# First weights prepared in pieces through eight attention tiles, matrix copies behind the last exponential, norm scales in two parts

## The edit

VectorE's work on the first weights is cut into pieces that stand between the row maxima of steps 24 to 31. The rounding of the weights is split (a first pass from step 29 on, the rest in step 30), with the second and third pass of each matrix now writing bf16, and the low-rank parts use fused operations. The groups of transposes are in a new order: the five of the low-rank path in tile 30, four small ones in tile 31, and the eight of the two matrices behind tile 31. The norm scales of tiles 0 to 27 are computed in the last attention steps, and those of tiles 28 to 31 inside the feed-forward block; the end of the feed-forward block is treated alike, with tiles 28 to 31 inside the block after it. Later uses of the same chain count two turns more (not shown).

```diff
@@ -129,8 +129,13 @@
 def layer_norm_scales(nc, dve, m, sqrt_turn, lo=0, hi=TILES):
-    stats, lnw, rstd, nmr = m.stats[:, lo:hi, :], m.lnw[:, :, lo:hi], m.rstd[:, lo:hi], m.nmr[:, lo:hi]
+    layer_norm_variances(nc, dve, m, sqrt_turn, lo, hi)
+    layer_norm_factors(nc, dve, m, sqrt_turn, lo, hi)
+def layer_norm_variances(nc, dve, m, sqrt_turn, lo, hi):
+    stats, lnw = m.stats[:, lo:hi, :], m.lnw[:, :, lo:hi]
     me, ve, mo, vo = (stats[:, :, k] for k in (1, 2, 4, 5))
     c = Chain(dve, m.ln_steps)
     c.n = LN_STEPS * (sqrt_turn - 1)
@@ -140,6 +145,12 @@
     c.link(nc.vector.tensor_tensor(lnw[:, 3, :], ve, vo, ALU.add))
     c.link(nc.vector.scalar_tensor_tensor(lnw[:, 4, :], lnw[:, 3, :], 1.0 / D, lnw[:, 2, :], ALU.mult, ALU.add))
+def layer_norm_factors(nc, dve, m, sqrt_turn, lo, hi):
+    lnw, rstd, nmr = m.lnw[:, :, lo:hi], m.rstd[:, lo:hi], m.nmr[:, lo:hi]
+    c = Chain(dve, m.ln_steps)
+    c.n = LN_STEPS * (sqrt_turn - 1) + LN_VAR
     dve.wait_ge(m.ln_sqrt, sqrt_turn)
     c.link(nc.vector.reciprocal(rstd, lnw[:, 5, :]))
@@ -151,6 +162,7 @@
 LN_STEPS = 11
+LATE = TILES - TB
 LN_VAR = 5
@@ -407,14 +419,59 @@
                 if k == 3:
                     nc.vector.bn_stats(stats[:, t.n, :], x_sb[:, t.n, :]).then_inc(att_steps, 1)
+            def prepare_weights(t, n):
+                if t == TILES - 8 and n in (1, 2, 3, NM):
+                    at = (1, 2, 3, NM).index(n)
+                    wts.row_sums(weights, 0, 2 * at, 2 * at + 2)
+                if t in (TILES - 7, TILES - 6) and n == 2:
+                    wts.row_sums(weights, 1, t - (TILES - 7), t - (TILES - 7) + 1)
+                if t in (TILES - 7, TILES - 6) and n == NM:
+                    wts.row_scales(weights, t - (TILES - 7))
+                if t == TILES - 5 and n == 1:
+                    wts.rank_parts(weights)
+                if t == TILES - 5 and n == 3:
+                    wts.v_scale(weights)
+                if t == TILES - 4 and n == 1:
+                    dve.wait_ge(rot_steps, ROT_STEPS * TILES)
+                    wts.v_square(weights)
+                if t == TILES - 4 and n == 3:
+                    wts.v_parts(weights)
+                if t == TILES - 4 and n == NM:
+                    wts.picks(weights)
+                if t == TILES - 3 and n in (1, 2):
+                    wts.magic(weights, 0, 4 * n - 4, 4 * n)
+                if t == TILES - 3 and n == 3:
+                    wts.last_parts(weights)
+                if t == TILES - 3 and n == NM:
+                    wts.magic(weights, 1, 0, DC)
+                if t == TILES - 2 and n == 1:
+                    dve.wait_ge(turned_ready, TILES)
+                    dve.wait_ge(hi_ready, TILES)
+                    dve.wait_ge(lo_ready, TILES)
+                    wts.ternary(weights, 0)
+                if t == TILES - 2 and n == NM:
+                    wts.ternary(weights, 1)
+                if t == TILES - 1 and n == 1:
+                    wts.low_parts(weights)
+                if t == TILES - 1 and n == NM:
+                    dve.wait_ge(att_steps, ATT_STEPS * LATE)
+                    layer_norm_variances(nc, dve, m, 3, 0, LATE)
+                if t == TILES and n == 0:
+                    wts.hidden_bound(weights)
             def step(t):
                 for n in range(NM + 1):
+                    if isinstance(t.it, int):
+                        prepare_weights(t.n, n)
                     if n == TURN_OUT and t.plus(-1).inside():
                         turn_out(t.plus(-1))
                     if n == TURN_PARTS and t.plus(5).inside():
                         turn_parts(t.plus(5))
                     if n == MAX_LOW and t.plus(1).inside():
                         max_low(t.plus(1))
+                    if isinstance(t.it, int) and t.n == TILES and n == ADD_OUT[1]:
+                        layer_norm_factors(nc, dve, m, 3, 0, LATE)
                     for k in range(2):
                         if n == ADD_OUT[k] and t.plus(-1).inside():
                             add_out(t.plus(-1), 3 * k)
@@ -429,25 +486,8 @@
                     dve.wait_ge(cmax_all, 2)
                     key_scales(1, B)
-                if isinstance(t.it, int) and t.n == TILES - 3:
-                    wts.row_scales(weights, 0)
-                    wts.row_scales(weights, 1)
-                if isinstance(t.it, int) and t.n == TILES - 2:
-                    wts.small_parts(weights)
-                if isinstance(t.it, int) and t.n == TILES - 1:
-                    dve.wait_ge(turned_ready, TILES)
-                    dve.wait_ge(hi_ready, TILES)
-                    dve.wait_ge(lo_ready, TILES)
-                    dve.wait_ge(rot_steps, ROT_STEPS * TILES)
-                    wts.ternary(weights, 0)
-                    wts.ternary(weights, 1)
-                    wts.low_parts(weights)
             steps(dve, step, TILES, RB, AHEAD, 1)
-            dve.wait_ge(att_steps, ATT_STEPS * TILES)
-            layer_norm_scales(nc, dve, m, 3)
-            wts.hidden_bound(weights)
         @block.gpsimd
         def _(pool):
@@ -588,15 +628,16 @@
                         load_v(t.plus(3))
                     if t.inside():
                         exps(t, e)
-                    if isinstance(t.it, int) and t.n == TILES - 1 and e == WEIGHTS_AT:
+                    if isinstance(t.it, int) and t.n == TILES - 2 and e == LOW_AT:
                         for written in scr_written:
                             act.wait_ge(written, 16 * TH * TILES // 2)
                         wts.turns.scalar(act, 0, wts.LOW)
+                    if isinstance(t.it, int) and t.n == TILES - 1 and e == SMALL_AT:
+                        wts.turns.scalar(act, wts.LOW, wts.SMALL)
             steps(act, step, TILES, RB, AHEAD, 1)
-            wts.turns.scalar(act, wts.LOW, wts.LOW + 4)
-            layer_norm_roots(nc, act, m, 3)
-            wts.turns.scalar(act, wts.LOW + 4)
+            layer_norm_roots(nc, act, m, 3, 0, LATE)
+            wts.turns.scalar(act, wts.SMALL)
         @block.tensor
         def _(pe):
@@ -677,11 +718,15 @@
                         exp_unit(t, e)
                     if isinstance(t.it, int) and t.n == SCALES_STEP and e == NE - 1:
                         spread_max(1, B)
-                    if isinstance(t.it, int) and t.n == TILES - 1 and e == WEIGHTS_AT:
+                    if isinstance(t.it, int) and t.n == TILES - 2 and e == LOW_AT:
                         pe.wait_ge(max_done, NM * TILES)
                         wts.turns.tensor(pe, 0, wts.LOW)
+                    if isinstance(t.it, int) and t.n == TILES - 1 and e == SMALL_AT:
+                        wts.turns.tensor(pe, wts.LOW, wts.SMALL)
+                    if isinstance(t.it, int) and t.n == TILES and e == 0:
+                        wts.turns.tensor(pe, wts.SMALL, wts.FC)
             steps(pe, step, TILES, RB, AHEAD, 1)
-            wts.turns.tensor(pe, wts.LOW)
+            wts.turns.tensor(pe, wts.FC)
 def rope_tables():
@@ -762,7 +807,7 @@
         self.v_sq = spare[0]
         self.low_full = spare[1]
         self.uT = sb("uT", [RANK, HID])
-        self.low_part = sb("low_part", [P, 3, HID], BF16)
+        self.low_part = sb("low_part", [P, 2, HID], BF16)
         self.loaded = {k: m.sem(f"w_{k}_loaded") for k in ("fc", "pj", "u", "v", "gates")}
         self.vec = m.sem("w_vec")
         self.ready = {}
@@ -782,30 +827,38 @@
             sp.dma_start(self.gw_raw[32 * k:32 * k + NH], A[f"L1_xattn_{name}gate_w"].rearrange("h (k d) -> h k d", d=D)).then_inc(loaded["gates"], 16)
             sp.dma_start(m.gate_bias[32 * k:32 * k + NH], A[f"L1_xattn_{name}gate_b"].unsqueeze(1)).then_inc(loaded["gates"], 16)
+    def row_sums(self, c, which, lo, hi):
+        nc, raw, size = self.nc, (self.fc_raw, self.pj_raw)[which], self.sizes[which]
+        if lo == 0:
+            c.eng.wait_ge(self.loaded[("fc", "pj")[which]], 16)
+        c.mark(nc.vector.tensor_reduce(size[:, 0, lo:hi], raw[:, lo:hi, :], AX.X, ALU.add, apply_absolute_value=True))
     def row_scales(self, c, which):
         nc, raw, size = self.nc, (self.fc_raw, self.pj_raw)[which], self.sizes[which]
-        c.eng.wait_ge(self.loaded[("fc", "pj")[which]], 16)
-        c.link(nc.vector.tensor_reduce(size[:, 0, :], raw[:], AX.X, ALU.add, apply_absolute_value=True))
+        c.sync()
         c.link(nc.vector.tensor_scalar(size[:, 1, :], size[:, 0, :], 1.0 / raw.shape[2], 1e-5, ALU.mult, ALU.max))
         self.ready["scales", which] = c.link(nc.vector.reciprocal(size[:, 2, :], size[:, 1, :]))
+    def magic(self, c, which, lo, hi):
+        nc, raw, size = self.nc, (self.fc_raw, self.pj_raw)[which], self.sizes[which]
+        for b in range(lo, hi):
+            c.mark(nc.vector.tensor_scalar(raw[:, b, :], raw[:, b, :], size[:, 2, b:b + 1], MAGIC, ALU.mult, ALU.add))
     def ternary(self, c, which):
-        nc, raw, size, tern = self.nc, (self.fc_raw, self.pj_raw)[which], self.sizes[which], self.tern[which]
```

(99 more changed lines are left out.)

## What the kernel has to compute

```python
def _layernorm(x, axis=-1, eps=1e-05):
    m = jnp.mean(x, axis=axis, keepdims=True)
    v = jnp.var(x, axis=axis, keepdims=True)
    return (x - m) / jnp.sqrt(v + eps)
...
    def _L0_ffn_ref(x, fast_b, w_fc, w_proj, u, v, gate):
        def _bitlinear(x, w_latent):
            scale = jax.lax.stop_gradient(jnp.clip(jnp.mean(jnp.abs(w_latent), axis=1, keepdims=True), 1e-05, None))
            tern = jnp.clip(jnp.round(w_latent / scale), -1.0, 1.0)
            w = w_latent + jax.lax.stop_gradient(tern - w_latent)
            return x @ (w * scale).T
        h = _bitlinear(x, w_fc) + gate * (x @ v.T @ fast_b.T @ u.T)
        r = jnp.maximum(h, 0.0)
        return _bitlinear(r * r, w_proj)
...
    x = x + _L0_xattn_ref(_layernorm(x, axis=-1), ctx_1024, ctx_1024)
    x = x + _L0_ffn_ref(_layernorm(x, axis=-1), L0_ffn_fast_b, L0_ffn_w_fc, L0_ffn_w_proj, L0_ffn_u, L0_ffn_v, L0_ffn_gate)
    x = x + _L1_xattn_ref(_layernorm(x, axis=-1), ctx_1024, ctx_1024, L1_xattn_igate_w, ...)
    x = x + _L1_ffn_ref(_layernorm(x, axis=-1), L1_ffn_clip_x, L1_ffn_clip_down, L1_ffn_w_gate, ...)
```

## Baseline

| | us |
|---|---|
| median of 3 runs | 1061.38 (1060.31 to 1062.08) |
| time of the profiled execution | 1066.06 |
| its span | 1064.3 |
| busy PE / DVE / ACT / POOL | 845.2 / 807.7 / 666.6 / 383.2 |
| mean granted TensorE clock, share of full | 0.908 |

### Its profile

The page is one execution under the profiler, slowest core; times in us unless marked ns, Lnnn a source line. Parts: engine busy times, 40 slices in busy tenths (PEclk is TensorE's granted clock), DMA queues, the critical chain, the costliest instruction groups (busy, mean ns, idle before and its releaser), DMA issues. The chain is left out here.

```text
span 1064.3 us, 19816 instructions
## 1 busy us (share of the span) xinstructions
PE 845.2 (79%) x6132; PEld 499.4 (47%) x6132; DVE 807.7 (76%) x1528; ACT 666.6 (63%) x1217; POOL 383.2 (36%) x362
## 2 busy tenths in 40 slices
PE   0379999999999985689899869489999997447756
PEld 0235545454445543245555644267666665312223
DVE  6757787877777877378878764747888888969978
ACT  4148787878787664467565345666555556368784
POOL 4455757566666210145445310063333331000000
PEclk9959999999999997699999979679898988769979
DMA  9436343434343400000000020000000000000013
GB/s 318 117 93 144 75 103 80 95 82 94 85 90 87 82 2 1 1 1 1 1 0 1 1 87 7 3 1 1 2 1 1 0 1 1 1 0 1 0 40 118
DMA packets 103493, 48.41 MB, mean 45 GB/s; under 512 B 75384, under 2 KB 98552, under 8 KB 103432
## 3 DMA queue, kind: packets, MB, share of 16 engines
q1 hardware_dynamic: 37384, 43.46, 14.0%
q10 hardware_dynamic: 66048, 4.20, 3.9%
HBM read 34.26 MB, written 12.58 MB: 44 GB/s over the span
## 5 line engine op out<-in xcount | busy, mean ns | idle before, releaser
L571 ACT ACTIVATE probs<-ps_exp,tile_scale 128x512 f32<-128x512 f32 x320 | 210.9, 679 | 84.2 <-PE ps_exp L646 79.1
L386 DVE TENSOR_REDUCE rowmax<-ps_max 128x2 f32<-128x256 f32 (+3 forms) x256 | 201.7, 810 | 27.1 <-PE ps_max L628 25.8
L627 PE MATMUL ps_max<-ks,qs 66*128 66x384 f16 (+3 forms) x512 | 131.8, 313 | 45.8 <-DMA qs<-zeros 26.3
L645 PE MATMUL ps_exp<-qs,ks 66*128 66x384 f16 (+3 forms) x512 | 135.9, 309 | 16.0 <-ACT probs L571 15.6
L1092 POOL TENSOR_TENSOR square<-relu 128x512 f32<-128x512 f32 x64 | 77.1, 1207 | 107.2 <-ACT relu L1060 102.2
L1612 ACT ACTIVATE gate_sb<-c_g,a_t 128x128 f32<-128x128 f32 x256 | 72.9, 368 | 62.2 <-PE c_g L1806 58.5
L628 PE MATMUL ps_max<-mask_qk,ident 128*128 128x128 bf16 x512 | 104.9, 227 | 0.0
L646 PE MATMUL ps_exp<-mask_kq,ident 128*128 128x128 bf16 x512 | 98.1, 223 | 0.0
L645 PEld LDWEIGHTS ps_exp<-qs,ks 66*128 66x128 f16 x512 | 50.7, 99 | 99.0 <-issue 41.8
L659 PE MATMUL ps_out<-probs,vs 128*32 128x512 f32 (+3 forms) x1024 | 91.4, 452 | 2.6 <-issue 1.5
L1796 PE MATMUL c_s<-q_diag,c_xT 128*128 128x512 f32 x128 | 76.2, 680 | 18.3 <-DVE pair L1654 14.2
(11 more groups left out here) (351 smaller groups left out, 1924.2 us busy)
## 6 DMA issues: line engine op xcount, KB each, us to landing
scratch<-parts SPq DMA_DIRECT2D x128, 64.0 KB, 2.4
qs<-scratch SPq DMA_DIRECT2D x64, 128.0 KB
ks<-scratch SPq DMA_DIRECT2D x64, 128.0 KB
c_sb<-in_ctx SPq DMA_DIRECT2D x8, 512.0 KB, 8.7
x_sb<-in_x SPq DMA_DIRECT2D x8, 512.0 KB, 8.8
vs<-in_ctx ACTq DMA_DIRECT2D x32, 128.0 KB, 3.3
out<-x_sb SPq DMA_DIRECT2D x8, 512.0 KB, 2.9
qs<-maxparts SPq DMA_DIRECT2D x64, 4.0 KB, 1.7
```

The lines of the kernel that those rows point to most:

```text
L386: nc.vector.tensor_reduce(rowmax[:, t.slot2, :].rearrange("p (g i) -> p g i", i=QB)[:, 2 * h:2 * h + 2, i], ps_max[n % 2][:, :, 0:P * (i + ...
L571: nc.scalar.activation(probs[:, prob_slot(t, e), :], ps_exp[e % 2][:], ACT.Exp, scale=tile_scale[:, t.slot:t.slot + 1]).then_inc(exp_done, 1)
L627: nc.tensor.matmul(o, qs[:, t.slot, g, P * i:P * (i + 1)], ks[:, t.slot, g, 0:P * (i + 1)], start=True, stop=False)
L645: nc.tensor.matmul(o, ks[:, t.slot, g, P * j:P * (j + 1)], qs[:, t.slot, g, P * j:POS], start=True, stop=False)
```

## A guess before measuring

TensorE and ScalarE were taken to pace the attention tiles, and a serial VectorE and ScalarE chain to bound the stage's end. Savings of 12.4 + 1.5 + 2.6 = 16.5 us gave 1045 us, range 1038 to 1053.

## Timing with the edit

The kernel now needs 0.62% less time.

The changed kernel took 1058.26 us (median of 20 runs, 1051.93 to 1065.89) against 1064.21 us of the kernel before in the same number of runs. The ratio is 0.9938, 95% interval 0.9916 to 0.9959: 0.6% faster, where 1.6% had been forecast. (The ratio is an estimate from the runs of both kernels and not the quotient of the two medians, which is 0.9944; so are the ratios further down.) The profiled execution took 1058.18 us.

A forecast was written before the change was run, and what follows sets the result against it.

The forecast's parts named there:

- The gap behind the last exponential: From the last exponential to the next block's first normalization: 18.8 us shrinks to 6.4 us, which removes 12.4 us.
- The attention tiles: In the attention tiles, with row sums no longer one lump: last exponential a net 1.5 us sooner, after losses from moved work.
- a wait of 2.48 us: In the attention tiles: the row sums in one lump held exponentials back by 2.48 us, which the change would end.
- strongest rival: Pieces between maxima stall TensorE 1.5 us in all eight tiles, last tile's turns cost 4: 1064 us; no separate chance given.
- The third part of the rival: After the attention tiles: a lower clock later takes 3 us, part of the 1064 us case.
- The next stage boundary: At the feed-forward block's end: scales between 614.64 and 618.25 shrink to the block entry, 2.6 us less net of late scales.
- a shorter idle gap keeps the clock up: After the attention end: the shorter idle gap may also keep TensorE's clock up; not counted in the sum.

## Afterwards

### Why the prediction was wrong: the tail gave what was forecast, the attention tiles took most of it back

The kernel got 6.0 us faster by the medians (7.8 by the two profiled spans) and not 16.5, because the weight preparation that was moved into the last eight attention tiles made those tiles 8.7 us longer, where a net gain of 1.5 us had been forecast.

**The gap behind the last exponential: right.** It was forecast to fall from 18.8 to 6.4 us, because only the table load, a square root and eight matrix copies stay there. It fell to 5.8: 1.28 for the table, 0.3 for the root, 8 copies of 0.52 us, and the block entry. The forecast's own terms (1.28, 0.3, 4.1 and 0.5) add up to 6.2 and not to 6.4, a slip of 0.2 us; the rest of the difference is the block entry, 0.3 us instead of 0.5, and a small overlap of the copies. The gain of 13.0 us is full. The last tile's transpose, sum and statistics fit beside the copies, as forecast.

**The attention tiles: wrong, and this decided the result.** The forecast put the net effect on the last exponential at 1.5 us sooner. It came 9.5 us later (417.20 instead of 407.71 us), 8.7 of them added between the last exponential of tile 23 and that of tile 31. That term was an estimate whose only row was a wait of 2.48 us before two exponentials, put down to the row sums; the losses that it set against this were never sized. Three amounts make up the 8.7 us:

- 6.3 us lost to the pieces of the weight preparation on VectorE among the row maxima. In tiles 24 to 26 of the kernel before, TensorE was busy 9.7 us of 10.5, and in tiles 27 to 29 it was busy 9.56 of 9.72. It takes its matmuls in the order of its program: when a maximum is late, the scores for the next maximum wait, and the scores for the exponentials behind them. Weight loads waiting for row maxima rose from 2.2 us in tiles 24 to 29 to 9.3, TensorE's largest wait there, and the six tiles took 6.3 us longer. With the row sums and the first rounding pass left out, 4.9 of the 6.3 us went away and those waits fell to 3.5 us.
- 5.4 us lost to the four small groups of transposes in tile 31. In the kernel before they stood behind the last exponential. In the tile they keep TensorE from the scores, and ScalarE made no exponential from 408.7 to 413.7 us. With them back behind the last exponential, tile 31 took 8.49 us instead of 13.93, while the gap behind it grew by 1.9 us.
- 3.0 us gained in tiles 30 and 31, the gain that the forecast had in mind. With the small groups back behind the last exponential, the two tiles took 22.5 us; before they took 25.4, with the row sums as one lump (2.28 and 2.29 us on VectorE) in tile 30. No run put the lump back by itself, so that this gain is the lump's is read from the traces.

With the pieces and the small groups both taken away the eight tiles took 85.97 us, as the kernel before did (85.98). The forecast had this outcome as its strongest rival, 16 us against its own sum (1.5 us in each of eight tiles and 4 us for the transposes in the last tile). Against that sum, 10.2 us came (8.7 lost where 1.5 was to be gained), about 1 us in each of six full tiles and 5.4 for the small groups. The third part of the rival, 3 us for a lower clock later on, did not come.

**The clock is part of both losses.** In tile 26 of the changed kernel the granted clock fell to half, 1.2 of 2.4 GHz, after TensorE had waited for two maxima in a row (0.60 and 0.59 us); it fell again behind the transposes of the low-rank path in tile 30, and was at half from 408.8 to 418.9 us, while the small groups were transposed and to the end of tile 31. In tile 26 the length went with it: 10.96 us at full clock (pieces left out), 12.54 at a mean of 0.86, and 15.68 at 0.67 in the kernel with the small groups moved back, whose work up to tile 30 and whose waits for maxima (9.3 us) are those of the changed kernel. The Trainium skill's page "TensorE: Matmul & The Clock Gate", section "What's actually happening", says that activity holds the clock at its upper level and that the idle engine falls back to the lower. The trace agrees on the two levels, as 384-column matmuls went from 0.33 to 0.53 us; but here the clock fell in a stretch in which TensorE's matmuls never paused for longer than 0.6 us and in which it was busy 0.71, 0.69 and 0.44 of the microseconds from 347 to 350. No run held the waits while it changed the clock. An estimate from the windows bounds its part: the length of a tile times the share of the clock that is missing is the most that a full clock could have saved in it. That is 1.8 us for tile 26 and 6.0 for tiles 30 and 31 of the changed kernel, against 3.4 for tiles 30 and 31 of the kernel before. By this estimate some 4.4 of the 8.7 us are clock, and the rest is waiting and the transposes themselves.

**The next stage boundary: 2.6 us forecast, 1.9 measured, by another sum.** The time from the last scaling of the feed-forward output to the next first normalization fell from 5.85 to 2.50 us, 3.35 less. Then 1.45 us were given back before the next stage: one of the late scale operations took 3.44 us, where the same one in the block before took 0.16, beginning 0.2 us after a GpSimd copy and ending with it (612.70 and 612.68 us), and ScalarE waited 2.95 us for the chain that it belongs to. In the kernel before the same copy stood beside no operation of the scales. In the feed-forward block no such copy stands beside it. On the page "SBUF — State Buffer", section "SBUF: two separate sides", the Trainium skill states that VectorE with two SBUF inputs and a GpSimd operation that reads SBUF exclude one another for a whole instruction. The two ends in the trace agree with it, and four more kernels, each the changed one with parts moved or left out elsewhere, show 3.44 or 3.45 us for it; no run here moved the copy.

**What had not been counted helped by 3.25 us.** From its first normalization to its last scaling the feed-forward block took 181.92 us instead of 185.17, with the same work, at a mean clock of 0.96 instead of 0.93 up to the next block. The gain came in two parts. 1.6 us of it were there by the first scaling of the output (51.4 us into the block instead of 53.0), and it was still 1.7 at the 14th of the 16; the four further kernels, with 5.8 to 7.7 us between the last exponential and the block instead of 18.8, all have this part (51.3 to 51.4 us). It fits the forecast's remark that a shorter idle gap keeps the clock up, but no run changed the gap alone: all five kernels with the change also compute the scales of tiles 28 to 31 inside the block. The other 1.6 us came in the last matmuls:

```profile
603.54 8.83 PE L1192 MATMUL b_o<-pj_w,relu 128*128 128x256 bf16 x64 [1.98 <-DVE relu L1120]
```

```profile
598.34 7.16 PE L1270 MATMUL b_o<-pj_w,relu 128*128 128x256 bf16 x64 [1.98 <-DVE relu L1196]
```

The same 64 matmuls behind the same wait of 1.98 us took 8.83 us before, with the clock at half for some 3 us of it, and 7.16 us after, at full clock. This part is not the short gap's: the kernel in which each step's pieces stood in one lump behind its last row maximum had a gap of 5.8 us too, and there the clock fell again, the 64 matmuls took 8.83 us and the block 183.6. Why it fell in two of the six profiles is open.

The sum by the traces: 13.0 + 3.35 + 3.25 us gained, 8.7 and 1.45 lost, and 1.7 lost in stretches that the change does not touch (0.8 ahead of tile 24, 0.9 behind the gates of the third layer), which makes the 7.8 us between the two spans; the medians differ by 6.0 us. The stretch ahead of tile 24 alone ended at 321.7 to 324.8 us in the six profiles, so differences of 1 to 3 us between spans say little.

### What to carry to other kernels

Idle time of an engine in a pipeline is no free room when another engine, itself busy over 90% of its time (9.7 of 10.5 us here), waits for it in every tile: size each piece moved into the tile against the waits of that other engine, and take as its price how much longer the whole tile gets, not the length of the piece. Move into a loop only what shortens the tail by more than it costs there: the small groups saved 1.9 us behind the last exponential and cost 5.4 us in the last tile. A lump is no way out by itself: with the same work in one lump behind each step's last maximum, the six tiles took 11.6 us longer than in the kernel before, in pieces 6.3. And look at what the busiest engine's clock did behind every wait.

### What the runs showed of the hardware

The clock fell after two waits of only 0.6 us in an otherwise busy stretch. And with the same work and the same waits, tile 26 was 2.1 us longer than before in one profile and 5.2 in another. That makes a tile with short waits dearer, and less repeatable, than the waits themselves. A VectorE operation on 128 x 4 elements took 3.44 us beside a GpSimd copy of 3.62 us, some twenty times the 0.16 us that it took one block earlier.
